# Two tiles of rows in every six chunks by single transfers at byte addresses, instead of one tile in every four chunks by row numbers

## The edit

FETCH_PARTS holds how many rows SyncE fetches in each chunk: (48, 40, 40) for three chunks, in place of 32 in each of four. A turn of the loop has six chunks and fetches two tiles, that of the third chunk (slot 0) and that of the sixth (slot 1), into two buffers; each tile's move and its semaphore now exist once per slot. GpSimd so gathers 1532 tiles in each layer instead of 1540. The numbers of the rows to fetch are loaded once at the start, VectorE shifts them left by 7 (128 bytes a row), ScalarE stores them to DRAM, and each turn loads 256 of them. SyncE loads them into registers 16 at a time (8 at the end of a part of 40) and uses them as byte offsets into the table seen as bytes.

```diff
-FETCH_PARTS = (32, 32, 32, 32)
+FETCH_PARTS = (48, 40, 40)
 FETCH_LOAD = 16
-FETCH_CHUNKS = len(FETCH_PARTS)
+FETCH_EVERY = len(FETCH_PARTS)
+FETCH_CHUNKS = RING * FETCH_EVERY
 FETCH_ROUNDS = FETCH_CHUNKS // RING
 FETCHES = ROUNDS // FETCH_ROUNDS
...
     x1 = nc.dram_tensor("x1_rows", [BLOCKS * P, FEAT], F32).ap()
     frame_dram = nc.dram_tensor("frames", [P, CHUNKS * TILES * GEO[1]], F32).ap()
+    fetch_dram = nc.dram_tensor("fetch_offsets", [FETCHES, RING * P], I32).ap()
     off_dram = nc.dram_tensor("window_offsets", [N_GROUPS], I32).ap()
...
-        fetch_index = sb("fetch_index", [1, P], I32)
-        fetched = sb("fetched", [P, FEAT])
+        fetch_index = sb("fetch_index", [1, RING * P], I32)
+        fetch_all = sb("fetch_all", [FETCHES, RING * P], I32)
+        fetched = slots(lambda z: sb(f"fetched{z}", [P, FEAT]))
...
                 self.rows_gathered = slots(lambda z: sem(f"l{n}_rows_gathered{z}"))
                 self.counts_reset = sem(f"l{n}_counts_reset")
-                self.tile_moved = sem(f"l{n}_tile_moved")
+                self.tile_moved = ring("tile_moved", 16)
                 self.rows_read = ring("rows_read")
                 self.rows_copied = ring("rows_copied")
...
         @block.sync
         def _(sp):
+            sp.dma_start(fetch_all[:], src_fetched).then_inc(loaded["fetch"], 16)
             sp.dma_start(dst_i[0:N_GROUPS // 4, :], dst_rows).then_inc(loaded["dst_rows"], 16)
             sp.dma_start(w1_sb[:], w1_0).then_inc(loaded["weights"], 16)
...
             for s in layers:
                 for semaphore, count in s.per_chunk:
                     sp.sem_inc(semaphore, count)
-                sp.sem_inc(s.tile_moved, 16)
             sp.sem_inc(frames_stored, 16)
             sp.dma_start(rel_sb[:], rel).then_inc(loaded["rel"], 16)
 
...
-            def fetch_rows(n, part):
-
-                table_rows = x if n == 0 else x1
-                p0 = sum(FETCH_PARTS[:part])
-                for p in range(p0, p0 + FETCH_PARTS[part], FETCH_LOAD):
-                    _, indices = nc.values_load_multi_w_load_instructions(
-                        fetch_index[0:1, p:p + FETCH_LOAD], engines=(mybir.EngineType.SP,), min_val=0, max_val=N_NODES - 1,
+            def fetch_rows(n, a, part):
+
+                rows_as_bytes = (x if n == 0 else x1).bitcast(U8).rearrange("r c -> (r c)")
+                row = FEAT * 4
+                end = sum(FETCH_PARTS[:part + 1])
+                for p in range(end - FETCH_PARTS[part], end, FETCH_LOAD):
+                    _, offsets = nc.values_load_multi_w_load_instructions(
+                        fetch_index[0:1, a * P + p:a * P + min(p + FETCH_LOAD, end)], engines=(mybir.EngineType.SP,),
+                        min_val=0, max_val=(N_NODES - 1) * row,
                         skip_runtime_bounds_check_because="the indices of the edges' sources are rows of the table")
-                    for a, index in enumerate(indices):
-                        sp.dma_start(fetched[p + a:p + a + 1, :], table_rows[bass.ds(index, 1), :]
-                                     ).then_inc(row_fetched, 16)
+                    for i, offset in enumerate(offsets):
+                        sp.dma_start(fetched[a][p + i:p + i + 1, :].bitcast(U8),
+                                     rows_as_bytes[bass.ds(offset, row)].unsqueeze(0)).then_inc(row_fetched, 16)
+
+            def move_tile(n, a, r):
+
+                s = layers[n]
+                sp.wait_ge(row_fetched, 16 * P)
+                sp.sem_clear(row_fetched)
+                sp.wait_ge(s.rows_read[a], r)
+                sp.wait_ge(s.rows_copied[a], r)
+                sp.dma_start(rows[a][:, TILES - 1, :], fetched[a][:]).then_inc(s.tile_moved[a], 16)
 
...
                         f = sp.snap(j * FETCHES + h + 1 + n * (count * FETCHES))
                         r0 = round_of(sp, j, h * FETCH_ROUNDS)
-                        sp.dma_start(fetch_index[:], src_fetched[bass.ds(h, 1), :]).then_inc(indices_loaded, 16)
+                        sp.dma_start(fetch_index[:], fetch_dram[bass.ds(h, 1), :]).then_inc(indices_loaded, 16)
                         for m in range(FETCH_CHUNKS):
-                            z = m % RING
+                            z, a = m % RING, m // FETCH_EVERY
                             r = round_of(sp, j, h * FETCH_ROUNDS + m // RING)
                             k = h * FETCH_CHUNKS + m
                             load_source(n, z, r, k)
                             load_mlp(n, z, r, k)
                             if m == 0:
-                                sp.wait_ge(s.tile_moved, r0 * 16)
-                                sp.sem_inc(s.tile_moved, (FETCH_ROUNDS - 1) * 16)
+                                for b in range(RING):
+                                    sp.wait_ge(s.tile_moved[b], r0 * 16)
+                                    sp.sem_inc(s.tile_moved[b], (b + 1) * 16)
                                 sp.wait_ge(indices_loaded, f * 16)
                                 if n == 1:
                                     sp.wait_ge(x1_stored, len(PIECES) * 16)
                                 sp.sem_inc(fetch_turns, 1)
-                            fetch_rows(n, m)
-                        sp.wait_ge(row_fetched, 16 * P)
-                        sp.sem_clear(row_fetched)
-                        sp.wait_ge(s.rows_read[RING - 1], r)
-                        sp.wait_ge(s.rows_copied[RING - 1], r)
-                        sp.dma_start(rows[RING - 1][:, TILES - 1, :], fetched[:]).then_inc(s.tile_moved, 16)
-                    sp.wait_ge(s.tile_moved, round_of(sp, j, FETCHES * FETCH_ROUNDS) * 16)
-                    sp.sem_inc(s.tile_moved, 16)
+                            if m == FETCH_EVERY + 1:
+                                sp.wait_ge(s.tile_moved[0], r * 16)
+                                sp.sem_inc(s.tile_moved[0], 16)
+                            fetch_rows(n, a, m % FETCH_EVERY)
+                            if m % FETCH_EVERY == FETCH_EVERY - 1:
+                                move_tile(n, a, r)
                     for z in range(RING):
                         r = round_of(sp, j, ROUNDS - 1)
+                        sp.wait_ge(s.tile_moved[z], r * 16)
+                        sp.sem_inc(s.tile_moved[z], 16)
                         load_source(n, z, r, (ROUNDS - 1) * RING + z)
                         load_mlp(n, z, r, (ROUNDS - 1) * RING + z)
 
...
+            sp.wait_ge(offsets_stored, 16)
             count = passes(sp)
             stream(0, count)
...
@@ -449,7 +467,7 @@
                     with pool.Fori(0, FETCHES) as h:
                         for m in range(FETCH_CHUNKS):
                             gather(n, m % RING, round_of(pool, j, h * FETCH_ROUNDS + m // RING),
-                                   TILES - (1 if m == FETCH_CHUNKS - 1 else 0))
+                                   TILES - (1 if m % FETCH_EVERY == FETCH_EVERY - 1 else 0))
                     for z in range(RING):
                         gather(n, z, round_of(pool, j, ROUNDS - 1), LAST_TILES if z == RING - 1 else TILES)
                     reset_counts(n, round_of(pool, j, ROUNDS - 1))
...
                 act.wait_ge(s.weights_used[z], r * HALVES[n])
                 act.wait_ge(s.rows_gathered[z], i * (16 * TILES) + 16 * TILES)
-                if z == RING - 1:
-                    act.wait_ge(s.tile_moved, r * 16 + 16)
+                act.wait_ge(s.tile_moved[z], r * 16 + 16)
...
 
+            act.wait_ge(offsets_scaled, 1)
+            act.dma_start(fetch_dram, fetch_all[:]).then_inc(offsets_stored, 16)
             square_lengths()
             spread_windows()
             root_lengths()
@@ -866,6 +885,9 @@
...
             st.done(nc.vector.memset(lowest[:], 0.0))
+            dve.wait_ge(loaded["fetch"], 16)
+            nc.vector.tensor_single_scalar(fetch_all[:], fetch_all[:], 7, ALU.logical_shift_left
+                                           ).then_inc(offsets_scaled, 1)
             dve.wait_ge(loaded["dst_rows"], 16)
             node = work[0:ROWS, 0:4 * GROUP]
...
                 dve.wait_ge(s.geo_copied[z], r + 1)
                 dve.wait_ge(s.rows_gathered[z], i * (16 * TILES) + 16 * TILES)
-                if z == RING - 1:
-                    dve.wait_ge(s.tile_moved, r * 16 + 16)
+                dve.wait_ge(s.tile_moved[z], r * 16 + 16)
                 v_ = rows[z][:, :, MUL:FEAT]
...
         "src": by_partition(padded(src, EDGES, 0)),
-        "src_fetched": padded(src, EDGES, 0).reshape(CHUNKS, TILES, P)[FETCH_CHUNKS - 1:FETCHES * FETCH_CHUNKS:FETCH_CHUNKS,
-                                                                       TILES - 1],
+        "src_fetched": padded(src, EDGES, 0).reshape(CHUNKS, TILES, P)[
+            FETCH_EVERY - 1:FETCHES * FETCH_CHUNKS:FETCH_EVERY, TILES - 1].reshape(FETCHES, RING * P),
         "dst": all_by_partition(dst_p),
```

(6 more changed lines are left out.)

## What the kernel has to compute

```python
def layer0(x, src, dst, sh, feat, W1, b1, W2, b2, si_w0, si_w1):      # 12500 nodes, 200000 edges, dst sorted
    h = relu(feat @ W1 + b1)                                            # feat: [200000, 32], h: [200000, 64]
    w_000, w_011, w_101, w_110 = (h @ W2 + b2).reshape(e, 4, 8, 8) by its second axis
    s_e, v_e = x[src][:, :8], x[src][:, 8:].reshape(e, 8, 3)            # the gathered rows: 32 floats, 128 bytes each
    m0 = 0.25 * (einsum(s_e * sh0, w_000) + einsum(v_e, sh1, w_110) / sqrt(3))
    m1 = 0.25 * (einsum(s_e, sh1, w_011) + einsum(v_e * sh0, w_101))
    return segment_sum([m0, m1], dst) + self_interaction(x, si_w0, si_w1)

def layer1(x, dist, rel, src, dst, w1, b1, w2, b2):
    R = relu(dist @ w1 + b1) @ w2 + b2                                  # weights of each edge
    msg = sums over paths of R * Y(rel / |rel|) * x[src]                # Y: spherical harmonics, fixed couplings
    return zeros.at[dst].add(msg)

x = layernorm(x + layer0(x, ...))
x = layernorm(x + layer1(x, ...))
```

## Baseline

| what | value |
|---|---|
| time, median of 3 runs | 4053.04 us (4050.44 to 4053.18) |
| time of the profiled execution | 4059.36 us |
| its span | 4057.4 us |
| GpSimd (POOL) busy | 2953.0 us, 73% |
| TensorE (PE) busy | 3377.3 us, 83% |
| VectorE (DVE) busy | 3460.9 us, 85% |
| ScalarE (ACT) busy | 2184.8 us, 54% |
| indirect gathers | 1540 in each layer |
| single-row fetches | 3072 in each layer |

### Profiler output for the unedited kernel

How to read it: one execution, slowest core, us unless ns; L and a number is a source line. 1 busy time by engine, 2 the same in 40 slices (tenths; PEclk the granted TensorE clock), 3 DMA queues, 4 the chain that set the end, 5 groups by cost and what they waited for, 6 DMA issues and landing times. The chain is left out here.

```text
span 4057.4 us, 95500 instructions
## 1 busy us (share of the span) xinstructions
PE 3377.3 (83%) x23156; PEld 1945.7 (48%) x23156; DVE 3460.9 (85%) x5277; ACT 2184.8 (54%) x6587; POOL 2953.0 (73%) x3087
## 2 busy tenths in 40 slices
PE   4777777777777777777559999999999999999996
PEld 3444444444444444444335555555555555555553
DVE  8888888888888888888759999889889888988887
ACT  3555555555555555555335565555555555555554
POOL 5777777777777777777377777777777777777772
PEclk7888888888888888888779999999999999999998
DMA  3111111111111111111212222222221222222221
GB/s 107 35 33 32 34 32 33 34 33 35 32 33 32 33 32 34 36 32 33 35 38 48 45 44 44 44 44 44 47 45 41 47 44 44 44 43 44 44 44 28
DMA packets 238827, 162.68 MB, mean 40 GB/s; under 512 B 143937, under 2 KB 212594, under 8 KB 238066
## 3 DMA queue, kind: packets, MB, share of 16 engines
q1 hardware_dynamic: 104338, 91.78, 8.7%
q0 software_dynamic: 98560, 50.66, 8.6%
q10 hardware_dynamic: 35650, 17.88, 1.7%
HBM read 148.83 MB, written 10.43 MB: 39 GB/s over the span
## 5 line engine op out<-in xcount | busy, mean ns | idle before, releaser
L430 POOL DMA_INDIRECT rows<-x_rows,src x1540 | 1483.2, 963 | 536.6 <-issue 526.6
L430 POOL DMA_INDIRECT rows<-in_x,src x1540 | 1468.9, 954 | 485.6 <-issue 472.3
L775 PE MATMUL red<-prod,ident 128*128 128x336 f32 (+1 forms) x4704 | 1511.2, 475 | 1.4 <-DVE prod L1073 1.2
L775 PEld LDWEIGHTS red<-prod,ident 128*128 128x128 f32 x4704 | 892.3, 195 | 635.4 <-issue 193.3
L1073 DVE TENSOR_TENSOR prod<-wps,arena 128x896 f32<-128x896 f32 x782 | 832.4, 1083 | 176.2 <-PE wps L762 159.0
L755 PE MATMUL wps<-bias_parts,ones 64*128 64x448 bf16 (+1 forms) x2346 | 471.4, 398 | 610.7 <-DVE prod L1067 452.4
L565 ACT ACTIVATE gap<-iota,slot_plan 128x128 bf16<-128x128 f32 x3136 | 935.6, 386 | 7.0
L762 PE MATMUL wps<-w_sb,hidden 64*128 64x448 f32 (+1 forms) x3920 | 746.9, 476 | 0.0
L583 ACT ACTIVATE arena<-red 128x336 f32<-128x336 f32 (+1 forms) x294 | 135.5, 461 | 1103.5 <-PE red L775 1102.9
L755 PEld LDWEIGHTS wps<-bias_parts,ones 64*128 64x128 bf16 x2346 | 114.6, 94 | 1135.3 <-DVE prod L1067 562.4
L1082 DVE TENSOR_REDUCE arena<-prod 128x384 f32<-128x3072 f32 (+1 forms) x195 | 520.9, 2671 | 0.1
(11 more groups left out here) (127 smaller groups left out, 3025.3 us busy)
## 6 DMA issues: line engine op xcount, KB each, us to landing
mlp<-in_dist SPq DMA_DIRECT2D x196, 256.0 KB
fetched<-in_x SPq DMA_DIRECT2D x3072, 0.1 KB
fetched<-x_rows SPq DMA_DIRECT2D x3072, 0.1 KB
mlp<-in_feat SPq DMA_DIRECT2D x98, 256.0 KB
rows<-in_x,src POOLq DMA_INDIRECT x1540
rows<-x_rows,src POOLq DMA_INDIRECT x1540
frames<-frame ACTq DMA_DIRECT2D x49, 144.0 KB
geo<-frames ACTq DMA_DIRECT2D x98, 72.0 KB
```

What stands on the lines that cost most here:

```text
L430: nc.gpsimd.indirect_dma_start(out=rows[z][:, t, :], out_offset=None, in_=table_rows, in_offset=bass.IndirectOffsetOnAxis(ap=src_sb[z][:, ...
L775: ins = nc.tensor.matmul(red[:, bank * 512:bank * 512 + cols], ident[:], pr[:, i, :, a:b, :], start=(i == 0), stop=(i == MUL - 1))
```

## Forecast, written ahead of the run

GpSimd was taken to bound the kernel before, SyncE the changed one: turns of 123 and 129 us, costing about 60 and 130 us over the layers, taken as 150 in all, gave 4205 us, between 4030 and 4280.

## Timing with the edit

Slower: a run takes 3.1% more time than it did.

| what | before | after |
|---|---|---|
| time, median | 4051.74 us (4 runs) | 4177.85 us (4 runs, 4175.94 to 4182.77) |
| ratio after / before | | 1.0314, 95% interval 1.0297 to 1.0330 |
| span of the profiled execution | 4057.4 us | 4177.1 us |
| indirect gathers in each layer | 1540 | 1532 |
| single-row fetches in each layer | 3072 | 4096 |

The change makes the kernel slower by 3.1%, 126 us. The first two lines answer to the earlier trace rows: GpSimd's gathers in the kernel after (count, shortest/median/longest ns, first and last start), and then all that GpSimd waited for ahead of them (us in total, times, longest).

A forecast was written before the change was run, and what follows sets the result against it.

The forecast's parts named there:

- a little time to spare: SyncE in the kernel before: waits of 6.1 (layer 0) and 2.7 us (layer 1) per four chunks, counted as room.
- 40 us that no row shows: Turn costs of about 60 and 130 us, taken as 150 in all because vanishing waits may hide a part.
- GpSimd as the bound of the kernel before: GpSimd's gathers follow each other with hardly a break, 1.263 and 1.275 us a tile, and set the pace.
- The 20 us that sixteen tiles less should give: GpSimd's gathers: eight tiles fewer in each layer, 16 x 1.27 = 20 us back if nothing else took over.
- What the byte offsets take away: SyncE's row transfers: the address's register operation goes (about 0.075 us), the MOVE stays; 0.335 us a transfer, 86 us for 256.
- The rest of SyncE's turn: SyncE's index loads, chunk loads, tile moves and loop, scaled by 1.5 with some 5 us: 37 and 43 us.
- What the turns cost: SyncE needs 123 and 129 us against 119.4 and 120.6 before; sixteen turns a layer cost about 60 and 130 us.
- The strongest way to the other side: SyncE's transfers lose both register instructions, about 0.27 us each; SyncE needs 105 and 112 us, GpSimd stays bound: 4034 us.

## Review

### Why the prediction was right

The prediction said: GpSimd's gathers bound the kernel before, SyncE has a little time to spare, and a third more single transfers use it up and more, so the kernel gets slower, to 4205 us. Measured: 4177.85 us, 1.0314 of before (1.0297 to 1.0330). The path was right, but it was held with little confidence: slower had a chance of 0.56, and the range began at 4030 us, below the kernel before. The sum put SyncE's turn 2 us too high in each layer and took off 40 us that no row shows; the two errors went against each other.

**The main cause** is SyncE's instruction time. In the changed kernel SyncE needs 120.8 us (layer 0) and 126.8 us (layer 1) for six chunks, where 94 gathers need 118.7 and 119.9, and the load of the next chunk's source numbers stands behind its row fetches. So GpSimd's wait for these numbers rose from 23.0 to 176.5 us; less 34.4 us by which the gathers' own time and gaps fell, that is 119.1 of the 119.7 us by which the span grew. Three measurements show it: with the row fetches made almost free for SyncE (one transfer for each 40 or 48 rows, other rows than the right ones, no register loads and a short return of the loop), both moves in place, the changed kernel took 4022.62 us; with one register operation put back ahead of each transfer, and the traffic as in the changed kernel, 4902.43 us; and the kernel before with nothing but slower register loads on SyncE took 4322.87 us.

**GpSimd as the bound of the kernel before: right.** SyncE's work was cut by the byte offsets alone, to 349 us of waiting in 1400 where it had 88, and the time stayed at 0.9998 of before (0.9988 to 1.0007). The 20 us that sixteen tiles less should give are there as soon as SyncE is out of the way (4022.62 us with one transfer for each part), and 10 us more, of which 9 are gathers 2 and 4 ns closer together; why they are is open.

**What the byte offsets take away: right in kind, a little small in size.** I expected the fused register operation to go and the MOVE to stay, and the trace shows that: no FUSED_REGOPS, and a MOVE for each transfer. I put its price at 0.075 us and a transfer at 0.335 us; the spacing went from 0.412 to 0.324 us, so it was 0.088. The instruction's own length in the trace is 37 ns: more than half of its price is time around it that no row names. For 256 transfers that is 83 us in place of 86, and SyncE's turn came out at 120.8 and 126.8 us and not at 123 and 129.

**The rest of SyncE's turn: near, and in part by luck.** I put it at 37 and 43 us; by the turns it is 37.9 and 43.9. But I had counted the wait for a tile's last rows to land as time to spare, and it stays: 24.6 us in 1400, 1.1 us for each of a turn's two tiles. SyncE's real room, the waits for a slot, was 88.0 us in 1400 and 35.3 in 1700, 5 and 2 us per four chunks, and not 6.1 and 2.7. I also took one move more and one loop return less for a turn, where against one and a half turns of before it is half of each. And in layer 1 the loop's return takes 4.8 us in place of 2.9, which I had not foreseen. What made up for these was not traced.

**What the turns cost: too large in both layers, and taken down by a guess.** I took sixteen turns of about 4 and 8 us too much over the 119.4 and 120.6 us that six chunks took before, some 60 and 130 us, and let waits hide 40 of the 190. The turns are 1.4 and 6.2 us over these figures, 22 and 99 us in sixteen turns, and the gathers' stretch grew by 18.3 us in layer 0 and by 100.9 us in layer 1. So next to nothing was hidden: GpSimd's wait for source numbers is 29.0 us in 400 to 1800 us (3.0 before), 2.5 us in each turn, and only from 100 to 400 us, where it is 1.9 us, does SyncE's lead at the start still cover some of it. The 40 us came from no row; without them the forecast would have been about 4245 us, 67 us off and not 27. That it came as near as it did is luck.

**Why layer 1 loses five times as much.** In layer 1 SyncE issues two loads of a chunk's inputs, 1.2 us in place of 0.36, and that is 0.9 us a chunk, 5 us in six chunks. Layer 1 had less slack from the start (35.3 us of waits for a slot in 1700 us, against 88.0 in 1400). And its loop's return is 2 us longer, some 30 of layer 1's 101 us.

**The strongest way to the other side** was that both register instructions vanish and a transfer takes 0.27 us. It did not happen. By the turn's sums, 256 transfers would have to take about 0.30 us each or less in layer 1 for GpSimd to stay the bound; they take 0.324.

The Trainium skill bears on this in "Perfetto Trace Analysis", section "What 'DMA-bound' means": a kernel can be bound on the sequencer that issues the transfers, whose track is then solid DMA slices. This case's trace agrees that the issuing queue is the bound (SyncE's only waits left are 24.6 us in 1400), but its track is not solid transfers: 256 of 0.225 us are 58 of a turn's 120.8 us, and register loads, moves, gaps and the loop's return are the others. In "DMA: Bandwidth & Descriptors", section "Issuing engines are not separate DMA queues", the Trainium skill says that the time to initiate a DMA is usually small relative to the DMA itself. For one row that holds here (0.23 us of issue, 1.1 us more until the last row has landed); for 128 in a row the issues add up to 41 us, and the landings do not.

### What to carry to other kernels

When work is moved from a busy engine to an idle-looking queue, add up that queue's time per turn of its loop, register instructions, loads and gaps included, and compare it with the pace of the engine to be relieved: here the room was 5 and 2 us in some 80 (layer 0 and layer 1), and the change asked for more. A wait that comes back in every turn, as that for the last rows to land, is no room. The sign of a full queue is that its waits for other engines vanish while the engine behind it starts to wait for its loads. Putting the loads that others wait for ahead of long runs of small transfers may help too, which no run here tried. Price an instruction by the spacing with and without it, not by its own length.

### What was not expected of the hardware

A register operation of 37 ns costs SyncE 0.088 us: with one put back ahead of each of the changed kernel's 8192 transfers, the kernel took 725 us more. A register load takes 1.23 us for 16 numbers and 0.56 us for 4, so a number costs 0.077 us when 16 are loaded at a time and 0.139 us when 4 are.

The return of SyncE's loop, from the end of a tile's move to the next turn's first transfer, has three lengths. It takes 2.8 to 3.1 us in layer 0 and 4.6 to 5.2 us in layer 1 of the changed kernel, and much the same with row numbers in place of byte offsets; 2.8 to 3.4 us in both layers of the kernel before; about 2.9 us in layer 1 but 0.56 us in layer 0 of the kernel before with byte offsets alone; and 0.5 to 0.6 us in both layers of the changed kernel with one transfer for each part of a fetch. The traces show what goes with it: transfers of 8 KB on the DMA queue that the profile calls "instruction". In the 228 returns of the six kernels, none falls into a return of 0.5 to 0.6 us, one into each of 2.7 to 3.4 us and two into each of 4.6 to 5.2 us. With one transfer for each part, which changes SyncE's loop alone, this queue moves nothing at all from 400 to 1800 us and from 2300 to 3900 us. So it is most likely SyncE's own instructions that it waits for when its loop starts again; a run that changes nothing but the length of the loop was not made, and why layer 1 of the changed kernel takes two such transfers is open. The price matters here: in layer 0 a turn is 2.1 us longer than its 94 gathers, and the return is 2.3 us longer than the short one.
